# Last batch transposed on TensorE, messages ahead of values, scatter rows numbered early

## What was changed

Three things, none of them in the loop's order of work on TensorE. (1) In period 33 (`final`) the exponentials of batch 31 are transposed on TensorE one head group at a time as f32, into the four score banks, and VectorE makes both fp16 halves out of PSUM; the attention products follow group by group. The normalising moves from GpSimd to VectorE, and the attention output is transposed on TensorE too, then split by ScalarE and VectorE. The copies of the exponentials of batch 31 on ScalarE and their low parts on GpSimd, and the DMA transposes, fall away. (2) In period 31 (`closing`) TensorE makes the second half of y ahead of the attention output, and the messages ahead of the values; VectorE adds the messages (`residual`) between the second and third score maximum. (3) In every late period GpSimd computes the scatter's row numbers and drains before it waits for the gated result and the stored output; the addition that moves `first_row` on now stands ahead of the scatter.

```diff
@@ -143,6 +143,8 @@
         ps_v = B[2]
         ps_msg = [B[0], B[1]]
         ps_proj = B[3]
+        ps_et = S
+        ps_ot = B[0]
         ps_bound = [B[2], B[2], S[2], B[2]]
 
 
@@ -363,7 +380,7 @@
                     turn_o(1, t - 2, o_lo_ready)
 
             for t in range(BATCHES + 2):
-                period(t, gnn=t < BATCHES, attn=0 < t <= BATCHES, tail=t > 1, nxt=t < BATCHES - 1)
+                period(t, gnn=t < BATCHES, attn=0 < t <= BATCHES, tail=1 < t <= BATCHES, nxt=t < BATCHES - 1)
             for buf in range(2):
                 sp.wait_ge(out_stored[buf], 16 * (BATCHES // 2))
                 sp.wait_ge(gated_added[buf], 16 * (BATCHES // 2))
@@ -417,25 +434,27 @@
                 if attn:
                     inverse_std(1, t - 1, moments2_ready, var2_ready, rstd2_ready)
                 if late:
-
+                    h = t - 3
                     buf, before = slot(half, par, 3)
                     if reused(before):
                         pool.wait_ge(gated_added[buf], before * 16)
-                    pool.wait_ge(gated_ready, t - 3 + 1)
-                    pool.wait_ge(out_stored[buf], before * 16 + 16)
+                    pool.wait_ge(picked_id_ready, t - 3 + 1)
+                    if reused(h):
+                        pool.wait_ge(picked_row_ready, h * 2)
                     pool.tensor_tensor(picked_row[buf][:, :], picked_id[buf][:, :], first_row[:, :], ALU.add)\
                         .then_inc(picked_row_ready, 1)
                     pool.drain()
+                    pool.wait_ge(out_stored[buf], before * 16 + 16)
+                    pool.wait_ge(gated_ready, t - 3 + 1)
+                    pool.tensor_tensor(first_row[:, :], first_row[:, :], batch_rows[:, :], ALU.add)\
+                        .then_inc(picked_row_ready, 1)
                     pool.indirect_dma_start(out_rows, bass.IndirectOffsetOnAxis(
                         ap=picked_row[buf][:, :].bitcast(mybir.dt.uint32), axis=0), gated[buf][:, :], None,
                         compute_op=ALU.add).then_inc(gated_added[buf], 16)
-                    pool.tensor_tensor(first_row[:, :], first_row[:, :], batch_rows[:, :], ALU.add)\
-                        .then_inc(picked_row_ready, 1)
                 if second(t):
                     weight_low(4)
-                if tail:
-                    if attn:
-                        pool.wait_ge(xn2_lo_ready, (t - 1) * TC + TC)
+                if tail and not final(t):
+                    pool.wait_ge(xn2_lo_ready, (t - 1) * TC + TC)
                     for i in range(1, GROUPS):
                         e_low(t - 2, i)
                 if nxt:
@@ -463,7 +482,7 @@
                                        ALU.mult).then_inc(w_scaled_by_pool, 1)
                     pool.wait_ge(w_scaled_by_pool, 1)
                     weight_low(6)
-                if attn:
+                if attn and not draining(t):
                     e_low(t - 1, 0)
 
             periods(period, pool.Fori)
@@ -594,6 +613,11 @@
                     high(y[0][:, 1, :], ps_y[1][:, :], y_psum, g * TC + 2, y_hi_ready)
                 if tail:
                     act.wait_ge(o_norm_ready, f * 2 + 2)
+                if final(t):
+                    act.wait_ge(ot_psum, 1)
+                    act.activation(o_t[0][:, :, :].rearrange("p k n -> p (k n)"), ps_ot[:, :], ACT.Copy)\
+                        .then_inc(ot_hi_ready, 1)
+                elif tail:
                     act.activation(o_s[0], o_norm[:, :, :].rearrange("p h d -> p (h d)"), ACT.Copy)\
                         .then_inc(o_hi_ready, 1)
                 if second(t):
@@ -602,9 +626,11 @@
                 if attn:
                     exponentials(a, 0)
                     exponentials(a, 1)
-                    e_high(a, 0)
+                    if not draining(t):
+                        e_high(a, 0)
                     exponentials(a, 2)
-                    e_high(a, 1)
+                    if not draining(t):
+                        e_high(a, 1)
                 if tail:
                     gated_projection()
                 if attn:
@@ -737,19 +763,25 @@
                     dve.wait_ge(e_ready, f * GROUPS + GROUPS)
                     dve.reciprocal(o_rec[:, :], e_sum[:, :]).then_inc(o_rec_ready, 1)
 
-                if attn:
-
-                    if reused(half_a):
-                        dve.wait_ge(out_stored[buf_a], half_a * 16)
-                    for c in range(TC):
-                        dve.wait_ge(msg_psum, a * TC + c + 1)
-                        dve.scalar_tensor_tensor(out=x_mid[buf_a][:, c, :], in0=ps_msg[c][:, :], scalar=unscale_w,
-                                                 in1=x_in[buf_a][:, c, :], op0=ALU.mult, op1=ALU.add)\
+                def residual(b, buf, before):
+
+                    if reused(before):
+                        dve.wait_ge(out_stored[buf], before * 16)
+                    for c in range(TC):
+                        dve.wait_ge(msg_psum, b * TC + c + 1)
+                        dve.scalar_tensor_tensor(out=x_mid[buf][:, c, :], in0=ps_msg[c][:, :], scalar=unscale_w,
+                                                 in1=x_in[buf][:, c, :], op0=ALU.mult, op1=ALU.add)\
                             .then_inc(x_mid_ready, 1)
-                    dve.wait_ge(x_mid_ready, a * TC + TC)
-                    for c in range(TC):
-                        statistics_of(1, c, x_mid[buf_a], stats2_ready)
+
+                def residual_statistics(b, buf):
+                    dve.wait_ge(x_mid_ready, b * TC + TC)
+                    for c in range(TC):
+                        statistics_of(1, c, x_mid[buf], stats2_ready)
                     moments_of(1, moments2_ready)
+
+                if attn and not draining(t):
+                    residual(a, buf_a, half_a)
+                    residual_statistics(a, buf_a)
                 if second(t):
                     weight_scales(2)
                     dve.scalar_tensor_tensor(out=unscale[:, 4:5], in0=w_pow[:, 3:4],
@@ -846,8 +878,6 @@
                     output_gate()
                 if nxt:
                     normalise(0, xn, x_in[buf_n], g + 1, rstd1_ready, xn_ready)
-                if tail and not attn:
-                    exponential_sums()
                 if attn:
                     low(q_t[1][:, :, :].rearrange("p k n -> p (k n)"), ps_q[:, :],
                         q_t[0][:, :, :].rearrange("p k n -> p (k n)"), q_hi_ready, a + 1, q_lo_ready)
@@ -866,6 +896,16 @@
                 if attn:
                     low(k_t[1][:, :, :].rearrange("p k n -> p (k n)"), ps_k[:, :],
                         k_t[0][:, :, :].rearrange("p k n -> p (k n)"), k_hi_ready, a + 1, k_lo_ready)
+                if closing(t):
+                    y_low(1)
+                if final(t):
+                    for i in range(GROUPS):
+                        dve.wait_ge(et_psum, i + 1)
+                        dve.tensor_copy(e_t[0][:, i, :, :].rearrange("p k n -> p (k n)"), ps_et[i][:, :])\
+                            .then_inc(et_hi_ready, 1)
+                        low(e_t[1][:, i, :, :].rearrange("p k n -> p (k n)"), ps_et[i][:, :],
+                            e_t[0][:, i, :, :].rearrange("p k n -> p (k n)"), et_hi_ready, i + 1, et_lo_ready)
+                    exponential_sums()
                 if tail:
 
                     for i in range(2):
@@ -873,7 +913,16 @@
                         dve.tensor_tensor(o_sum[:, 8 * i:8 * i + 8, :],
                                           ps_o[i][:, :].rearrange("p (h s d) -> p h s d", s=2, d=DH)[:, :, 0, :],
                                           o_cross[:, 8 * i:8 * i + 8, :], ALU.add).then_inc(o_sum_ready, 1)
-                if gnn:
+                if final(t):
+                    dve.wait_ge(o_rec_ready, BATCHES)
+                    for i in range(2):
+                        dve.wait_ge(o_sum_ready, f * 2 + i + 1)
+                        dve.tensor_tensor(o_norm[:, 8 * i:8 * i + 8, :], o_sum[:, 8 * i:8 * i + 8, :],
+                                          o_rec[:, 8 * i:8 * i + 8].unsqueeze(2).to_broadcast([P, 8, DH]),
+                                          ALU.mult).then_inc(o_norm_ready, 1)
+                    low(o_t[1][:, :, :].rearrange("p k n -> p (k n)"), ps_ot[:, :],
+                        o_t[0][:, :, :].rearrange("p k n -> p (k n)"), ot_hi_ready, 1, ot_lo_ready)
+                if gnn and not closing(t):
                     y_low(1)
                 if first(t):
                     weight_maximum(5)
@@ -888,12 +937,16 @@
                 if attn:
                     dve.wait_ge(scores_psum, a + 1)
                     for i in range(GROUPS):
+                        if closing(t) and i == 2:
+                            residual(g, buf_g, half)
                         dve.tensor_reduce(s_max[:, 4 * i:4 * i + 4],
                                           ps_scores[i][:, :].rearrange("p (j n) -> p j n", n=P), AX.X, ALU.max)\
```

(93 more changed lines are left out.)

## What the kernel has to compute

```python
def gnn(feature, graph, weight, wq, wk):
    output = einsum('bni,io->bno', feature, weight)
    q, k = feature @ wq, feature @ wk
    alpha = maximum(einsum('bno,bmo->bnm', q, k), 0.0) * (graph != 0)
    alpha = softmax(alpha, axis=1)
    return einsum('bnm,bmo->bno', alpha, output)

def routed_attention(x, Wg, Wq, Wk, Wv, Wo):          # 16 heads of 32
    gate = sigmoid((x @ Wg)[..., 0])
    _, idx = top_k(gate, 128)
    a = take_along_axis(x, idx[..., None], axis=1)
    scores = einsum('bqhd,bkhd->bhqk', heads(a @ Wq), heads(a @ Wk)) / sqrt(32)
    o = einsum('bhqk,bkhd->bqhd', softmax(scores), heads(a @ Wv)) @ Wo
    return zeros_like(x).at[batch, idx].set(o * gate_at_idx)

x = x + gnn(layernorm(x), adj, ...)
x = x + routed_attention(layernorm(x), ...)
```

## Baseline

| | |
|---|---|
| median of 3 runs | 1035.3 us (1034.79 to 1037.46) |
| profiled execution, its own time | 1034.49 us |
| its span | 1032.7 us |
| TensorE busy (PE) | 960.6 us, 93% of the span |
| VectorE busy (DVE) | 819.5 us, 79% |
| ScalarE busy (ACT) | 610.7 us, 59% |
| GpSimd busy (POOL) | 454.5 us, 44% |
| granted TensorE clock, mean | 0.977 |

### Profiler output for the unedited kernel

The page is one execution under the profiler, slowest core; times in us unless marked ns, Lnnn a source line. Parts: engine busy times, 40 slices in busy tenths (PEclk is TensorE's granted clock), DMA queues, the critical chain, the costliest instruction groups (busy, mean ns, idle before and its releaser), DMA issues. The chain is left out here.

```text
span 1032.7 us, 27915 instructions
## 1 busy us (share of the span) xinstructions
PE 960.6 (93%) x10628; PEld 682.7 (66%) x10628; DVE 819.5 (79%) x2094; ACT 610.7 (59%) x1807; POOL 454.5 (44%) x531
## 2 busy tenths in 40 slices
PE   3885999999999999999999999999999999999762
PEld 1462777766676777766776777766777777766541
DVE  6778888888888888888888888888888888888740
ACT  1354556666665556667665556667665566666550
POOL 2226344354444454454444454454444444453332
PEclk9996999999999999999999999999999999999985
DMA  9121565665554555555544655555544656554243
GB/s 338 39 62 43 102 131 117 126 120 122 120 113 99 115 127 117 122 121 118 120 110 96 125 122 122 122 117 122 115 106 99 132 120 123 122 116 95 65 65 51
DMA packets 274148, 116.65 MB, mean 113 GB/s; under 512 B 241728, under 2 KB 249920, under 8 KB 274112
## 3 DMA queue, kind: packets, MB, share of 16 engines
q1 hardware_dynamic: 269504, 107.80, 46.1%
q0 software_dynamic: 4608, 8.39, 6.4%
HBM read 32.77 MB, written 25.17 MB: 56 GB/s over the span
## 5 line engine op out<-in xcount | busy, mean ns | idle before, releaser
L516 ACT ACTIVATE e<-bank,s_bias,unscale 128x128 f32<-128x128 f32 x512 | 229.2, 479 | 47.6 <-DVE s_bias L895 47.6
L413 POOL TENSOR_TENSOR w_lo<-e,w_hi 128x512 f16<-128x512 f32 x128 | 146.1, 1170 | 232.5 <-ACT w_hi L523 133.9
L446 POOL TENSOR_TENSOR w_lo<-xn,w_hi 128x512 f16<-128x512 f32 x62 | 70.5, 1157 | 158.6 <-DVE alpha_lo L625 158.6
L477 ACT ACTIVATE y_hi<-bank 128x512 f16<-128x512 f32 x64 | 38.2, 597 | 134.2 <-PE bank L917 134.2
L516 ACT ACTIVATION_READ_ACCUMULATOR e<-bank,s_bias,unscale 128x1 f32 x512 | 116.0, 227 | 0.0
L917 PE MATMUL bank<-sel_t_hi,w_hi 128*128 128x128 f16 x1024 | 99.6, 220 | 3.0 <-ACT sel_t_hi L477 1.4
L574 ACT ACTIVATE al_exp<-al_relu,al_bias,unscale 128x256 f32<-128x256 f32 x64 | 37.9, 593 | 107.2 <-DVE al_bias L843 107.2
L917 PE MATMUL bank<-sel_t_lo,w_hi 128*128 128x128 f16 x1024 | 99.5, 220 | 0.0
L917 PE MATMUL bank<-sel_t_hi,w_lo 128*128 128x128 f16 x1024 | 99.5, 220 | 0.0
L623 DVE TENSOR_TENSOR y_lo<-bank,y_hi 128x512 f16<-128x512 f32 x64 | 44.2, 691 | 64.3 <-ACT y_hi L477 63.5
L891 DVE TENSOR_REDUCE s_max<-bank 128x4 f32<-128x512 f32 x128 | 88.4, 690 | 0.4 <-PE bank L1110 0.4
(11 more groups left out here) (151 smaller groups left out, 2437.8 us busy)
## 6 DMA issues: line engine op xcount, KB each, us to landing
x_in<-in_x SPq DMA_DIRECT2D x32, 512.0 KB, 4.7
out<-x_mid SPq DMA_DIRECT2D x32, 512.0 KB, 3.1
adj_in<-in_adj_t SPq DMA_DIRECT2D x32, 256.0 KB, 2.8
e_t_hi<-w_hi SPq DMA_TRANSPOSE x128, 3.7
e_t_lo<-w_lo SPq DMA_TRANSPOSE x128, 2.5
w_raw<-in_gnn_wq_t SPq DMA_DIRECT2D x1, 1024.0 KB, 5.6
w_raw<-in_gnn_wk_t SPq DMA_DIRECT2D x1, 1024.0 KB, 8.0
w_raw<-in_gnn_w SPq DMA_DIRECT2D x1, 1024.0 KB, 10.9
```

The source lines that it names most:

```text
L413: pool.tensor_tensor(e_s[1][:, i, :], e[:, i, :, :].rearrange("p k n -> p (k n)"), e_s[0][:, i, :], ALU.subtract).then_inc(e_lo_ready, 1)
L446: pool.tensor_tensor(xn_s[1][:, c, :], xn[:, c, :], xn_s[0][:, c, :], ALU.subtract)\
L477: act.activation(dst, src, ACT.Copy, scale=scale).then_inc(done, 1)
L516: last = act.activation(e[:, i, j, :], ps_scores[i][:, j * P:j * P + P], ACT.Exp, bias=s_bias[:, h:h + 1], scale=unscale_scores, accum_out ...
```

## A guess before measuring

The prediction took the tail to be bound by two DMA transpose trips, all on the path. Savings of 7.3 us there and 0.4 us from row numbers gave 1035.3 - 7.7 = 1027.6 us, range 1024.6 to 1029.8.

## On the chip

Run time went down by 0.79%.

| | before | after |
|---|---|---|
| median | 1036.64 us (5 runs, 1034.79 to 1037.46) | 1027.39 us (5 runs, 1026.43 to 1030.93) |
| span of the profiled execution | 1032.7 us | 1025.3 us |
| mean granted clock | 0.977 | 0.980 |

The ratio is 0.9921, with a 95% interval of 0.9899 to 0.9942: faster, by about 0.8%. From the medians it is 9.2 us, from the two spans 7.4 us; the spans say where they are.

A forecast was written before the change was run, and what follows sets the result against it.

The forecast's parts named there:

- The last projection starts near 1013.0: Kernel tail, batch 31: the last projection starts near 1013.0 instead of 1020.27 us, as both DMA transpose waits go; 7.3 us saved.
- Four head groups of exponentials take 5.7 us: Tail: VectorE casts (0.68 us) and subtracts (as much, estimated) per group; four groups run from about 1003.3 to 1009.0, 5.7 us.
- Products 0.4, copy and sum 1.3, normalising 0.9, transposes 0.5, copy 0.8: Tail, between the four groups and the last projection: estimated us of each step, from instructions of these sizes.
- The clock stays low for the projection: Last projection: clock stays at 0.50, TensorE mostly waiting, projection keeps 5.2 us; a risen clock would shorten it some 2.5 us.
- Early row numbers save 0.4 us: Between last gated write and scatter: one small instruction and a drain leave the 1.9 us, another addition enters; 0.4 us saved.
- The last graph period counts zero: Reordered last graph period: messages perhaps 1.5 us sooner, but VectorE's maxima still precede the statistics; zero saved.

## Looking back

### Why the prediction was right, and one step of it was not

The prediction was 1027.6 us, reckoned from 1035.3 us before; the measured median is 1027.39 us, with 1036.64 us for the kernel before in the same comparison. That the two times agree to 0.2 us is in part luck: the saving was forecast at 7.7 us and measured at 9.2 us between the medians and 7.4 us between the two profiled spans.

**The main cause: at the end of the kernel nothing hides two trips through DMA transposes, and both were on the path.** Before, TensorE stood idle for 10.93 us for the transposed exponentials of the last batch and 6.11 us for its transposed output. In their place came a chain of TensorE, VectorE and ScalarE work that is 7.1 us shorter, from one gated write to the next, of the 7.4 us between the spans. With only the transposes of the last batch moved to TensorE the ratio was 0.994 (0.9922 to 0.9958), and the time between the last two gated writes fell from 23.64 to 16.04 us (16.56 with the whole change); with only the other parts of the change the ratio was 0.9992 (0.9979 to 1.0006) and the distance 23.62 us. The exponentials' trip is worth 4.4 us and the output's 2.7 us, each to about half a us, by a kernel that kept the second one: there the distance was 19.28 us. The Trainium skill, in "DMA: Bandwidth & Descriptors", section "Rules for kernel authors", advises issuing a DMA early, computing, and waiting late, so that its fixed cost overlaps. The trace agrees: in the last 108 us before, with four batches' work in them, TensorE waited for the exponentials' transposes once, and that was at the end, where no compute was left.

- *The last projection starts near 1013.0 instead of 1020.27, 7.3 us sooner.* It started at 1013.28, 6.99 us sooner, and the last gated write at 1018.62 instead of 1025.47, 6.85 us sooner. After had come into this stretch 0.23 us late.
- *Four head groups of exponentials take 5.7 us, from 1003.3 to 1009.0, since VectorE casts and subtracts for each.* The time came out (1003.51 to 1009.20, 5.69 us), **the reason only in part: this is the step that failed.** The sum had VectorE alone as the pace, with small gaps. Left to itself VectorE needs 5.38 us for its eight instructions, 1.32 us a group: so it was where TensorE transposed all groups first (1004.05 to 1009.43), and so it was, with TensorE's order unchanged, in the kernel that kept the output's DMA transposes, where the full clock held there and four transposes took 0.64 us (1005.33 to 1010.71). At the low one of TensorE's two clock levels (1.2 GHz in place of 2.4), where four took 1.09 us, TensorE's alternation of f32 transposes and a group's products stands level with it: 1.25 us a group, read where ScalarE casts and VectorE is ahead (transposes start at 1005.44 and 1006.69).

  So relieving one engine alone did little. With three of VectorE's casts moved to ScalarE the distance between the last two gated writes fell only from 16.56 to 16.38 us, and with TensorE's order changed alone to 16.26; both together gave 13.99. Of these last 2.6 us some 0.7 are, as an estimate, a higher clock: four transposes took 0.66 us in place of 1.10, and the projection 5.10 us in place of 5.34. These three are single runs, and no run has the casts moved, TensorE's order unchanged and the full clock. The Trainium skill, in "TensorE: Matmul & The Clock Gate", "Part 4: PE-mode transpose", says that such a transpose lands in PSUM and needs a VectorE copy behind it. The trace agrees, with 0.69 us for each copy, half of VectorE's work on a group.
- *Products 0.4, copy and sum 1.3, normalising 0.9, transposes 0.5, copy 0.8: 3.9 us.* It was 4.08 us (1009.20 to 1013.28). The transposes were undersized, four took 1.09 us at the low clock; normalising (0.75 us) and the copy (0.60 us) were oversized and made up for most of it.
- *The clock stays low for the projection, since TensorE is mostly waiting.* It did stay low: 0.51 granted from 1005 to 1015 us, and 5.34 us from the projection's start to the gated write. The reason given doesn't fit: TensorE was busy for 6.55 of those 10 us.
- *Early row numbers save 0.4 us.* From the last gated write to the scatter 1.88 became 1.48 us; the idle time ahead of the scatter's issue, with the drain in it, went from 0.87 to 0.46 us. That the drain is what left this path is argued from the change, not tested by itself.
- *The last graph period counts zero.* The messages' addition came 1.85 us sooner on the trace's clock, the statistics 0.26 us, and VectorE's wait for rstd shrank from 1.11 to 0.18 us, filled by the value copies: 0.2 us at most.

Still open: the timed medians differ by 9.2 us, the spans by 7.4 us. The interval (6.0 to 10.5 us of 1036.64) covers both, and no run tells which is nearer.

### What to carry to other kernels

A transfer that costs nothing in a pipelined loop can cost its whole latency in the last pass, so price the end of the pipeline by its own waits and give it its own code. Where two engines alternate over small groups, reckon both cycles, and at the clock that will be granted: at 1.32 us a group for VectorE and 1.25 us for TensorE at the low clock, relieving one of them bought 0.2 or 0.3 us and relieving both 2.6, some 0.7 of it, as an estimate, from a higher clock. Moving work to an earlier place in one engine's queue helps only if the next engine has time for it there.

### What the runs showed of the hardware

The granted clock falls at different places in executions whose work is the same up to there. With the whole change and in the kernel that keeps the output's DMA transposes, TensorE is idle for 2.43 and 2.42 us ahead of the projection of batch 30, which starts at 999.27 and 999.40. The projection's second pass then ran at the full clock with the whole change, 1.03 us for four products, and at the low one in the other kernel, 1.91 us; the gated write follows 2.79 and 4.48 us after the projection's start. The windows of 5 us there, of the whole change and then of that kernel:

```profile
1000.00:1005.00 5.00, 3.10 (x19) 1.57 (x18) 1.46 (x3) 3.13 (x13) 1.63 (x3) 1.00 0.00 0
```

```profile
1000.00:1005.00 5.00, 4.18 (x14) 1.55 (x13) 0.00 (x0) 1.95 (x8) 0.19 (x1) 0.68 0.00 0
```

A few us later it is the other way round (0.51 and 1.00 from 1005 to 1010 us). One execution can so stand 1.8 us off another at the same instruction, a quarter of the 7.1 us that this change takes out of the tail: distances inside the tail, not absolute starts, compare its variants.
